# Six full expert tiles run in front of the last two sequences' plan, and dispatched rows turned by TensorE

## The diff under test

The last two iterations of the pipeline become a `bridge` on every engine. A first plan, made from the counts after six sequences, picks six tiles of 256 rows that are already full (`early_plan`); they run while sequences 6 and 7 are routed, and the final plan covers the rows that are left (26 full and seven half tiles). Rows are dispatched in fp32; a plain DMA loads them, TensorE transposes them in fp32, and ScalarE and VectorE split the columns into high and low halves. Token numbers are copied out of the row buffer by GpSimd. One of three chunks of low weights a sequence moves from VectorE to GpSimd, with a scaling pass on ScalarE, and GpSimd no longer makes low halves of rows; the routing words are written by ScalarE. The division by the weight scale moves into VectorE's weighting. Some PSUM banks are exchanged, and waits with them. `final_plan` is the plan of before, taken over the rows that are left.

```diff
+EARLY, AHEAD = 6, 17
-SETUP, ROUTE_A, ROUTE_B, PLAN, WSTEPS = 16, 12, 8, 29, 4
+SETUP, ROUTE_A, ROUTE_B, PLAN, WSTEPS = 16, 12, 5, 29, 6
...
+            def tile_in(j, c):
+                i = Tile(j, c)
+                wait_apart(sp, ("tx_done", i.upto(1, -3)),
+                               ("w_ready", i.upto(WSTEPS, -3 * WSTEPS)))
+                row = sp.value_load(roff[0:1, bass.ds(i.n, 1)], min_val=0, max_val=SPARE)
+                sp.dma_start(row_buffer(tile_words, i), rows_dram[bass.ds(row, i.rows), :].rearrange("(s p) n -> p s n", p=P)).then_inc(xg_in[i.slot], 16)
+
+            def early_rows(tiles):
+
+                sp.wait_ge(S["early_done"], AHEAD)
+                for i in range(2):
+                    sp.wait_ge(disp[i], 16 * 2 * C * (NSEQ - 2) // 2)
+                for c in tiles:
+                    sp.wait_ge(S["ot_done"], NH * (NSEQ - 1 if c < 2 else NSEQ))
+                    tile_in(0, c)
...
+                if c == NSEQ - 1:
+                    early_rows(range(4))
+            early_rows(range(4, EARLY))
...
-                sp.dma_start_transpose(xTm(i), rows16_dram[bass.ds(row, i.rows), 0:2 * D]).then_inc(xg_in[i.slot], 16)
-                sp.dma_start(meta(i, I32), rows_dram[bass.ds(row, i.rows), D:D + 4].rearrange("(s p) n -> p s n", p=P)).then_inc(xm_in[i.slot], 16)
...
-            def mixed(b, last):
-
-                if not last:
-                    wait(pe, "xT_ready", b.upto(2, 4))
-                wait(pe, "x2T_ready", b.upto(KD, 0))
+            def mixed(b):
+
+                wait(pe, "sq_ready", b.upto(NH))
                 for c in range(C):
                     for h in range(NH):
-                        mm = pe.matmul(bank(c // 2)[:, c % 2 * D:(c % 2 + 1) * D], ots[:, h, chunk(c)], wos[:, h, :],
+                        mm = pe.matmul(bank(6 + c // 2)[:, c % 2 * D:(c % 2 + 1) * D], ots[:, h, chunk(c)], wos[:, h, :],
                                        start=h == 0, stop=h == NH - 1)
...
+            def tile_transposed(i):
+
+                wait(pe, xg_in[i.slot], i.turn * 16 + 16)
+                single = isinstance(i.n, int) and i.n <= EARLY
+                wait(pe, "xl_ready", i.upto(1, 0 if single else -1))
+                for k in range(KD):
+                    for s in range(i.parts):
+                        mm = pe.transpose(tx_bank(i)[:, k * i.rows + s * P:k * i.rows + (s + 1) * P],
+                                          row_buffer(tile_rows, i)[:, s, k * P:(k + 1) * P], ident)
+                mm.then_inc(S["tx_done"], 1)
...
-                pe.wait_ge(xg_in[i.slot], i.turn * 16 + 16)
+                pe.wait_ge(S["xl_ready"], i.upto(1))
...
+            def tile(j, c, t=True, u=True):
+                i, z = Tile(j, c), Tile(j, c - 1)
+                if t:
+                    tile_transposed(Tile(j, c + 1))
                 if u:
...
+            def bridge():
+
+                z, b = Seq(0, NSEQ - 2), Seq(0, NSEQ - 1)
+                early = [Tile(0, c) for c in range(EARLY + 1)]
+                states(b)
+                transposed_x2(z)
+                outputs(b)
+                gates(z)
+                squares(b)
+                pe.wait_ge(S["early_done"], AHEAD)
+                tile_transposed(early[0])
+                mixed(b)
+                ranks(z)
+                tile_transposed(early[1])
+                up(early[0], expert(early[0]))
+                tile_transposed(early[2])
+                up(early[1], expert(early[1]))
+                transposed_x2(b, first=6, last=True)
+                wait(pe, "x2T_ready", b.upto(KD))
+                pe.wait_ge(S["we_low"], NCH)
+                down(early[0], expert(early[0]))
+                gates(b, last=True)
+                tile_transposed(early[3])
+                up(early[2], expert(early[2]))
+                ranks(b)
+                down(early[1], expert(early[1]))
+                for c in range(3, EARLY):
+                    if c + 1 < EARLY:
+                        tile_transposed(early[c + 1])
+                    up(early[c], expert(early[c]))
+                    down(early[c - 1], expert(early[c - 1]))
+                pe.wait_ge(S["plan_done"], PLAN)
+                tile_transposed(early[EARLY])
...
+                if q == 1:
+                    wait(act, "we_high", m + 1)
+                    act.activation(wst[:, slot], wst[:, slot], ACT.Copy, scale=SW).then_inc(S["we_scaled"], 1)
...
-                    act.activation(xn2[:, c], xr[:, c], ACT.Identity, bias=sh2[:, c:c + 1], scale=rs2[:, c:c + 1])\
+                    act.activation(rows[:, b.par, c, 0:D], xr[:, c], ACT.Identity, bias=sh2[:, c:c + 1], scale=rs2[:, c:c + 1])\
                         .then_inc(S["xn2_ready"], 1)
...
-                    act.activation(rows[:, z.par, :, 0:D], xn2[:], ACT.Copy).then_inc(S["rowhi_ready"], 1)
...
+            def columns_high(a):
+                act.wait_ge(S["tx_done"], a.upto(1))
+                wait(act, "g1_done", a.upto(FJ, -FJ))
+                act.activation(xTm(a)[:, 0:KD, :], tx_bank(a)[:, 0:KD * a.rows].rearrange("p (q t) -> p q t", t=a.rows), ACT.Copy)\
+                    .then_inc(S["xh_ready"], 1)
...
+            def bridge():
+
+                z, b = Seq(0, NSEQ - 2), Seq(0, NSEQ - 1)
+                early = [Tile(0, c) for c in range(EARLY + 1)]
+                slot = lambda q: (CPS * (NSEQ - 1) + q) % 2
+                x2_columns(z)
+                outputs_in(b)
+                high_weights(b, 0, slot(0))
+                columns_high(early[0])
+                high_weights(b, 1, slot(1))
+                routing_words(z)
+                high_weights(b, 2, slot(2))
+                columns_high(early[1])
+                act.wait_ge(S["early_done"], AHEAD)
+                gated(early[0])
+                normalise2(b)
+                columns_high(early[2])
+                gated(early[1])
+                x2_columns(b, first=6)
+                columns_high(early[3])
+                gated(early[2])
+                routing_words(b)
+                for c in range(3, EARLY):
+                    if c + 1 < EARLY:
+                        columns_high(early[c + 1])
+                    gated(early[c])
+                act.wait_ge(S["plan_done"], PLAN)
+                columns_high(early[EARLY])
...
-                step(dve.tensor_copy(words[:, :, D + 3], lidx[:, :, 0]), hold=False)
-                step(dve.tensor_scalar(words[:, :, D + 1], wsig[:, 1], 1 / (SH * SW), None, ALU.mult))
-                step(dve.scalar_tensor_tensor(out=words[:, :, D + 2], in0=wsig[:, 0], scalar=1 / (SH * SW), in1=words[:, :, D + 1],
-                                              op0=ALU.mult, op1=ALU.subtract), hold=False)
...
-                    low_weights(b, 1)
...
+            def early_plan():
+
+                step, k = chain("early_done", None, 0)
+                late = lambda v: v.unsqueeze(1).broadcast_to((P, EARLY, E))
+                slot, took, free = const("tile")[:, 0:EARLY], taken[:, 0], taken[:, 1]
...
+            def final_plan():
+
+                step, k = chain("plan_done", None, 0)
+                wide, all_ = NW - EARLY, NT - EARLY
...
+            def columns_low(a):
+                dve.wait_ge(S["xh_ready"], a.upto(1))
+                dve.tensor_tensor(xTm(a)[:, KD:2 * KD, :], tx_bank(a)[:, 0:KD * a.rows].rearrange("p (q t) -> p q t", t=a.rows),
+                                  xTm(a)[:, 0:KD, :], ALU.subtract).then_inc(S["xl_ready"], 1)
...
+            def bridge():
+
+                z, b = Seq(0, NSEQ - 2), Seq(0, NSEQ - 1)
+                early = [Tile(0, c) for c in range(EARLY + 1)]
+                states(b)
+                early_plan()
+                low_weights(b, 0)
+                mean_square(b)
+                route_a(z)
+                columns_low(early[0])
+                residual(b)
+                stats2(b)
+                columns_low(early[1])
+                route_b(z)
+                low_weights(b, 2)
+                hidden(early[0])
+                columns_low(early[2])
+                hidden(early[1])
+                route_a(b)
+                results(early[0])
+                columns_low(early[3])
+                route_b(b)
+                hidden(early[2])
+                results(early[1])
+                final_plan()
+                for c in range(3, EARLY):
+                    if c + 1 < EARLY:
+                        columns_low(early[c + 1])
+                    hidden(early[c])
+                    results(early[c - 1])
+                columns_low(early[EARLY])
...
+            def low_weights(b, q):
+                m, slot = b.n * CPS + q, (CPS * b.c + q) % 2
+                pool.wait_ge(S["we_scaled"], b.upto(1))
+                pool.wait_ge(S["we_low"], m)
+                pool.tensor_tensor(wes[:, 1, bass.ds(m * WCH, WCH)], wst[:, slot], wes[:, 0, bass.ds(m * WCH, WCH)],
+                                   ALU.subtract).then_inc(S["we_low"], 1)
```

(147 more changed lines are left out.)

329 lines of the change are left out of this document (160 added, 169 removed).

## The computation

```python
x = x + attention(layernorm(x))          # 2 heads of 128, gated scan along 512 tokens, RMS norm, Wo
xf = layernorm(x).reshape(4096, 256)
gate = xf @ gate_w                       # 8 experts
weights, sel = top_k(gate, k=2);  weights = softmax(weights)
h = swiglu(einsum('ecd,td->tec', dense_1_w, xf) + dense_1_b)    # 256 -> 2 x 512
y = einsum('edf,tef->ted', dense_2_w, h) + dense_2_b            # 512 -> 256
out = x + sum over the two chosen experts of weights * y
```

## Where the time went without the edit

| what | before |
|---|---|
| median of 3 runs (lowest to highest) | 654.83 us (653.61 to 657.65) |
| the profiled execution: time, span | 654.47 us, 652.6 us |
| busy over the span: TensorE, VectorE, ScalarE, GpSimd | 542.7, 430.1, 280.9, 395.8 us |
| 25 to 235 us: TensorE, VectorE busy of 210 us | 176.16, 195.72 us, clock 0.87 |
| 270 to 305 us: TensorE, VectorE, GpSimd busy of 35 us | 17.08, 19.17, 22.23 us, clock 0.67 |
| 305 to 325 us: TensorE, VectorE, GpSimd busy of 20 us | 4.58, 4.45, 7.62 us, clock 0.50 |
| 345 to 630 us: TensorE, VectorE, ScalarE, GpSimd busy of 285 us | 280.25, 153.11, 111.91, 208.82 us, clock 1.00 |

### One profiled run, no edit

How to read it: one execution, slowest core, us unless ns; L and a number is a source line. 1 busy time by engine, 2 the same in 40 slices (tenths; PEclk the granted TensorE clock), 3 DMA queues, 4 the chain that set the end, 5 groups by cost and what they waited for, 6 DMA issues and landing times.

```text
span 652.6 us, 14709 instructions
## 1 busy us (share of the span) xinstructions
PE 542.7 (83%) x4299; PEld 443.5 (68%) x4300; DVE 430.1 (66%) x809; ACT 280.9 (43%) x582; POOL 395.8 (61%) x415
## 2 busy tenths in 40 slices
PE   0668889788979898841399999999999999999882
PEld 0246677667767776731288888888888888887661
DVE  3789899999999999457055555555555555555431
ACT  3426556365656473530143333334444433334340
POOL 1322345758576675666218777776777777787542
PEclk9878989879898898775599999999999999999997
DMA  8200614171625152424514544444444444443422
GB/s 241 87 2 0 194 61 159 41 222 60 213 77 188 56 180 74 163 97 138 141 19 65 61 57 64 65 65 63 65 60 64 61 61 64 65 60 47 61 29 23
DMA packets 80653, 57.32 MB, mean 88 GB/s; under 512 B 50914, under 2 KB 75106, under 8 KB 80610
## 3 DMA queue, kind: packets, MB, share of 16 engines
q1 hardware_dynamic: 67316, 38.97, 22.8%
q0 software_dynamic: 13296, 17.83, 16.6%
HBM read 22.79 MB, written 24.68 MB: 73 GB/s over the span
## 4 chain that ended last, share of the span: by engine, by line
PE 55%; DVE 28%; issue 6%; DMA 4%; ACT 3%; SPq 2%; POOL 1%; DVEq 0%; POOLq 0%; ACTq 0%
PE ps L550 29%; PE ps L564 14%; DVE ff L757 6%; PE ps L386 3%; DVE wes L835 3%; DVE st L712 2%; PE ps L560 2%; DVE onehot L808 2%; DVE ff L725 2%; DVE xr L844 2%; DVE qt L752 1%; DMA out<-x2T,xT 1%; DVE qq L746 1%; PE ps L379 1%; DMA qt<-wqkv 1%
## 5 line engine op out<-in xcount | busy, mean ns | idle before, releaser
L550 PE MATMUL ps<-rows,wes 128*128 128x256 f16 (+1 forms) x1872 | 203.3, 266 | 21.0 <-DMA rows<-dispatched_rows 19.7
L550 PEld LDWEIGHTS ps<-rows,wes 128*128 x1872 | 174.3, 98 | 45.6 <-issue 22.8
L1082 POOL DMA_INDIRECT out<-x2T,xT x71 | 114.9, 1618 | 91.5 <-DVE x2T L985 72.3
L1020 POOL DMA_INDIRECT dispatched_rows<-rows,dest x64 | 71.7, 1120 | 26.9 <-issue 24.4
L694 ACT ACTIVATE kk<-ps,b1s 128x256 f32<-128x256 f32 (+1 forms) x80 | 36.2, 453 | 95.5 <-PE ps L550 95.4
L694 ACT ACTIVATE qq<-ps,b1s 128x256 f32<-128x256 f32 (+1 forms) x76 | 34.8, 457 | 92.4 <-PE ps L550 92.3
L972 DVE TENSOR_SCALAR ff<-ff 128x1024 f32<-128x1024 f32 (+1 forms) x20 | 14.2, 710 | 89.1 <-ACT ff L696 89.1
L1071 POOL TENSOR_TENSOR wrow<-xT,pt 128x2 f32<-128x2 f32 (+1 forms) x39 | 56.4, 1447 | 9.7 <-DMA xT<-dispatched_rows 9.7
L972 DVE TENSOR_SCALAR at<-at 128x1024 f32<-128x1024 f32 (+1 forms) x19 | 13.2, 693 | 68.0 <-ACT at L696 68.0
L386 PE MATMUL ps<-xT,wp 128*128 128x512 f16 x192 | 48.2, 405 | 9.5 <-ACT kk L632 5.1
L564 PE MATMUL ps<-wes,ots 128*128 x432 | 53.4, 273 | 0.0
(11 more groups left out here) (146 smaller groups left out, 1013.7 us busy)
## 6 DMA issues: line engine op xcount, KB each, us to landing
wst<-we SPq DMA_DIRECT2D x24, 512.0 KB, 3.8
xs<-x SPq DMA_DIRECT2D x8, 512.0 KB, 4.7
xr<-x SPq DMA_DIRECT2D x8, 512.0 KB, 4.2
out<-xr SPq DMA_DIRECT2D x8, 512.0 KB, 2.9
dispatched_rows<-pads SPq DMA_DIRECT2D x9, 260.0 KB, 3.5
out<-x2T,xT POOLq DMA_INDIRECT x71, 3.9
dispatched_rows<-rows,dest POOLq DMA_INDIRECT x64, 3.5
qt<-wqkv SPq DMA_DIRECT2D x1, 768.0 KB, 7.7
```

What stands on the lines that cost most here:

```text
L550: mm = pe.matmul(bank(j)[:, g * RT:g * RT + i.rows], lhs, xTm(i)[:, 2 * c + k, :], start=n == 0, stop=n == len(terms) - 1)
L1020: pool.indirect_dma_start(rows_dram, bass.IndirectOffsetOnAxis(ap=dest[:, z.par, i, c_:c_ + 1], axis=0), rows_i[:, z.par, c_, :], None).th ...
L1082: pool.indirect_dma_start(out, bass.IndirectOffsetOnAxis(ap=meta(z, I32)[:, s, 0:1], axis=0), y_of(z)[:, s], None, compute_op=ALU.add).the ...
```

## On the chip

Run time went down by 3.2%.

The kernel after takes 633.93 us (median of 4 runs, 630.32 to 635.72) beside 654.22 us before (now four runs, one more than above): ratio 0.9678, 95% interval 0.9645 to 0.971. The profiled execution has a span of 631.8 us, before 652.6 us, so 20.8 us are to be explained.

The account below looks back on a forecast made before the run. VectorE was taken to set the pace while sequences are routed, TensorE after the plan. Tile 6 at 325 us, plus 332 remaining, minus 48 for early tiles, plus 19 for turning, gave 628 us, range 608 to 647.

Parts of the forecast that it names:

- the filled hollow: TensorE's 57 us between last iteration's start and first expert matmul: six full tiles there take out about 48 us.
- Every tile is turned by TensorE, about 19 us: Tile stage: fp32 transposes at 0.16 us each add 0.65 us a full tile, about 19 us over 26 full, seven half tiles.
- One chunk and three words, about 1.5 us over six iterations: Iterations: VectorE loses its 1.2 us middle weight chunk and three routing-word operations; roughly 1.5 us, bridge starts near 254 us.
- First matmul of tile 0 near 269 us: Bridge, TensorE: the first early tile waits for sequence 5's dispatch and its own load; first matmul near 269 us.
- Tile 6 near 325 us: End of bridge: six ups, five downs, interleaved routing and VectorE's final plan put tile 6 near 325 us.
- GpSimd is the danger: Tile stage: two added GpSimd operations over 1.5 us each set a 9.8 us tile, end near 662 us; slower 0.05.
- dropping the transposing DMA buys nothing in the later tiles: Tile loads: the load was waited for only at the start, so dropping the DMA transpose gains nothing later.

## Looking back

### Why the prediction came near

The time forecast was 628 us, in a range of 608 to 647 us; measured were 633.9 us. The direction and the filled hollow were right. Four of the sizes were not, and one source of the shorter iterations was missed; the errors, between 5 and 12 us each, cancel to 3.8 us, so that the time came so near is in part luck.

**The main cause.** The span fell by 20.8 us. From the last sequence's states (TensorE's first matmuls in the last iteration) to tile 6 (the first tile behind the six early ones) it took 88.7 instead of 107.8 us, 19.1 us less, as early tiles fill the hollow there; the iterations ahead of it are 15.8 us shorter; 14.1 us are paid back after tile 6. Without the early place nothing is left of the gain: with all else kept and the six tiles put behind the plan and the padding, the kernel took 656.5 us, 0.7% more than before, its first tile again started 57 us after the last sequence's states, and tile 6 came after 112.4 us.

**"Every tile is turned by TensorE, about 19 us" was right in kind and too dear.** It was priced by the busy time of transpositions of the routing stage, 0.16 us each, where some groups of eight ran at half the clock (1.91 us a group before, 1.04 us for the same group after). In the tiles the clock is full, and four lengthen a tile by 0.44 us instead of 0.65 us. In all 14.1 us came back, about 1.8 us of them in tile 6's matmuls at a reduced clock (7.15 instead of 5.40 us), which four of the other six traces with these tiles do not have. With every transposition done twice a tile grew by another 0.44 us and the kernel lost another 13.4 us by the ratios, 10.3 us by the medians, so they lie on the path.

**"One chunk and three words, about 1.5 us over six iterations" was mis-sized.** What moved from VectorE was to give 9 us; the iterations fell by 15.8 us. Put back alone, the weight chunk lengthened them by 7.4 us and the routing words by 0.8 us, so the chunk was sized right and the words a little too dear. The missed term is the low half of the rows, which GpSimd no longer makes: a subtraction of its size put back on GpSimd alone cost 4.7 us, as GpSimd's products for the keys then run beside VectorE's one-hot step (1.34 instead of 0.29 us). The rest, some 3 us, may be one weight step of 6.14 us before (2.73 us after); no run shows it.

**"First matmul of tile 0 near 269 us" is the step that failed most.** It put tile 0's first matmul 15 us after the last sequence's states; it came 27.3 us after them, at 274.8 us, though those states came 6.5 us sooner than forecast. The chain in between was not added up: sequence 5's dispatch begins 1.6 us after the states and its eight issues start from 249.1 to 259.1 us; the last takes 4.7 us to land, the tile's load another 2.8 us, and the rows are turned from 267.7 us. TensorE's output projection (5.4 us), some counts for the routing and the next tile's turning fill the 7.1 us that are left. Part of the delay is the price of the moved chunk, which was overlooked: on GpSimd its subtraction (2.1 us) stands ahead of that dispatch. With the chunk back on VectorE tile 0 started 23.8 us after the states and tile 6 85.1 us, where three traces with the chunk moved have 87.2 to 89.3 us. So by the traces the chunk's move gave 7.4 us and cost 2 to 4 us; by the times it gave about 5 us, with intervals that overlap. With the output projection put ahead of the wait for the rows tile 0 started 24.6 us after the states, but the ratio, 0.9672 beside 0.9678, shows no gain.

**"Tile 6 near 325 us" fell with it.** Tile 0 to tile 6 took 61.4 us, not 56 us. A full tile was priced at 8.1 us, with its two bias matmuls of 0.21 us left out; it took 8.5 us before, and 8.9 us with turning. The six tiles taken out were thus worth 50.6 us, not 48 us (320.4 to 371.1 us before). TensorE also waited 1.9 us for the last sequence's columns and 2.3 us for tile 6's.

Against the span of 631.8 us, measured less forecast: iterations -6.5 us, first rows +12.3 us, tile 0 to tile 6 +5.4 us, after tile 6 -7.4 us, together 3.8 us over 628 us.

**"GpSimd is the danger" did not come about.** The forecast feared that GpSimd would set a tile of 9.8 us and 662 us in all; the tile took 8.93 us. Two more operations a tile came to 30 copies of 1.33 us and 30 subtractions of 0.74 us, yet GpSimd still waited for VectorE's weighting for 40 us of the 260 us looked at, and doubled transpositions lengthened a tile by just their own time. That dropping the transposing DMA buys nothing in the later tiles also held: their 8.93 us are the 8.49 us of before and the 0.44 us of turning.

### What to carry to other kernels

Work moved into a hollow is worth what the hollow still costs after the routing that fills it has been stretched: cut both traces at the same two instructions and take the difference, rather than the sum of the work moved. When an operation moves to an engine that looks idle, see what stands behind it in that engine's order; here the subtraction delayed the dispatch on which the new early tiles wait. And price an operation on the path by rows at the granted clock of the stretch where it will run.

### What the runs showed of the hardware

VectorE and GpSimd hold each other up, for a whole run of instructions in one place. In the kernel before, a weight step on VectorE, usually 1.2 us long, took 6.14 us beside a subtraction and two products on GpSimd (124.0 to 128.7 us) and ended 1.1 us after them. With a subtraction put back on GpSimd, a pair of one-hot steps on VectorE took 1.34 us beside GpSimd's two products and 0.29 us without them, and the products took 3.56 us instead of 2.47 us. The Trainium skill, "SBUF — State Buffer", section "SBUF: two separate sides", says that a VectorE operation with two SBUF inputs and a GpSimd operation that reads SBUF share a port pair as an exclusive lock, and that the later one blocks for the whole instruction. The traces agree with it in that both VectorE steps have two SBUF inputs and were held up beside GpSimd. The 6.14 us are longer than a block of one instruction would make them: the longest GpSimd instruction there took 2.12 us.

TensorE's clock took back part of an earlier start. Before, in 301 to 320 us, TensorE did nothing and was granted 0.50 of full speed, the lower of its two levels (1.2 and 2.4 GHz); its first 96 matmuls took 13.57 us, and from 328 us on the clock was full. After, 48 matmuls of tile 0 took 5.43 us at full clock. With the output projection put ahead of the wait for the rows tile 0 began 2.7 us sooner, but the same 48 matmuls took 6.99 us at a mean granted clock of 0.77. Which tile meets the lower clock differs between traces: tile 6 took 7.15 us at 0.76 in the kernel after, behind a wait of 2.3 us, and 5.41 us behind the same wait with a subtraction put back on GpSimd, where tile 4 took 7.08 us.

GpSimd's small steps had no fixed price. The six weight steps of a 128 x 2 tile took 0.19 to 0.24 us each at 292 to 294 us, while VectorE stood idle, and in the tile stage their means ran from 0.24 us to 1.41 us. That VectorE's work is the reason is not shown by a run.
